# Three-term softmax denominators with five GpSimd sums a unit, and the waits of a key tile moved to its head

## What was changed

GpSimd makes five sums a unit: (0+1), (2+3), then tiles 4, 5 and 6 are added. Tile 7 of `probs` goes to TensorE as a third term of the denominators. `den_begin`, behind key tile 3, multiplies the second accumulator and tile 7; `DEN` itself, now behind key tile 4, multiplies the first accumulator. The counts of `t_add` follow, and what overwrites tile 7 waits for `DEN`. In a key tile, the wait of `fill_pair` on the row-maximum reductions stands ahead of `scores`, `weighted` has no wait on the exponential of its own (that of `scores` covers it, but for the last tile of the last unit), and a pair of fills signals once instead of twice.

```diff
@@ -226,7 +226,7 @@
 
         PRO = [(-3, "T1"), (-3, "K0"), (-3, "K1"), (-2, "T1"), (-1, "T1")]
 
-        SLOT = {"K0": 1, "K1": 1, "T1": 2, "DEN": 3}
+        SLOT = {"K0": 1, "K1": 1, "T1": 2, "DEN": 4}
         BODY = []
         for lu in range(UNITS):
             names = {0: ["K0"], 1: ["K1"]}.get(lu % 4, []) if lu // 4 + 1 < GROUPS else []
@@ -245,7 +245,7 @@
 
             return {0: 4, 1: 5}[v] if v < 2 else misc_index(v - 3, "T1") + 1
 
-        ADDS = [1, 1, 2, 2, 3, 4, 5, 6]
+        ADDS = [1, 1, 2, 2, 3, 4, 5]
         YS_ALL = [16 + 16 * ((XTILES + 1 - h) // 2) for h in range(2)]
         YB_ALL = [16 * ((NT - 1 - r) // YR + 1) for r in range(YR)]
 
@@ -403,7 +403,10 @@
                 sp.wait_ge(t_cst[1], 16 + 16 * (units // 2))
                 if b:
                     sp.wait_ge(t_pv, 8 * (UNITS - 1) + tb + 1)
-                    sp.wait_ge(t_add, 6 * (UNITS - 1) + ADDS[tb])
+                    if tb < 7:
+                        sp.wait_ge(t_add, 5 * (UNITS - 1) + ADDS[tb])
+                    else:
+                        sp.wait_ge(t_misc, misc_index(UNITS, "DEN") + 1)
                 src = cd[P * b * 16:P * (b + 1) * 16, :].rearrange("(c s p) q -> s p c q", s=2, p=P)
                 sp.dma_start(ct[t], src[half, :, :, q0 * P:(q0 + 1) * P]).then_inc(o_ct[t], 16)
 
@@ -533,11 +536,11 @@
 
             for lu in range(UNITS):
                 u2 = lu % 2
-                for a, (first, kt) in enumerate([(0, 1), (2, 3), (None, 4), (None, 5), (None, 6), (None, 7)]):
+                for a, (first, kt) in enumerate([(0, 1), (2, 3), (None, 4), (None, 5), (None, 6)]):
                     pool.wait_ge(t_e, 8 * lu + kt + 1)
                     o = acc[:, u2, a % 2, :, :]
                     if first is None:
-                        pool.wait_ge(t_add, 6 * lu + a - 1)
+                        pool.wait_ge(t_add, 5 * lu + a - 1)
                         nc.gpsimd.tensor_tensor(o, o, probs[:, kt, :, :], ALU.add).then_inc(t_add, 1)
                     else:
                         if a == 0 and lu >= 2:
@@ -684,7 +687,10 @@
                     act.wait_ge(t_s, 8 * lu + kt + 1)
                     if lu:
                         act.wait_ge(t_pv, 8 * (lu - 1) + kt + 1)
-                        act.wait_ge(t_add, 6 * (lu - 1) + ADDS[kt])
+                        if kt < 7:
+                            act.wait_ge(t_add, 5 * (lu - 1) + ADDS[kt])
+                        else:
+                            act.wait_ge(t_misc, misc_index(lu, "DEN") + 1)
                     nc.scalar.activation(probs[:, kt, :, :], ps_s[:, :].rearrange("p (h q) -> p h q", h=2),
                                          ACT.Exp, scale=SCALE).then_inc(t_e, 1)
                     if kt == 0 and lu:
@@ -1170,8 +1176,24 @@
                 step(i * 2 + (NT + 2), 0, i * 16 + 32, lambda: e0, e1, lambda: slot_of(i * 2 + 3))
 
 
+            def den_sum(part, start=False, stop=False):
+
+                for e in range(2):
+                    for half in range(2):
+                        row = 32 * (2 * e + half)
+                        last = mm(ps_misc[row:row + 32, 0:QH // 2], ones[:, 0:32],
+                                  part[:, e, half * (QH // 2):(half + 1) * (QH // 2)], start=start, stop=stop)
+                return last
+
+            def den_begin(lu):
+
+                pe.wait_ge(t_miscev, misc_index(lu, "DEN"))
+                pe.wait_ge(t_add, 5 * (lu - 1) + 4)
+                den_sum(acc[:, (lu - 1) % 2, 1, :, :], start=True)
+                den_sum(probs[:, 7, :, :])
+
             def misc(lu, name):
-                if (lu, name) != PRO[0]:
+                if (lu, name) != PRO[0] and name != "DEN":
                     pe.wait_ge(t_miscev, misc_index(lu, name))
                 if name == "T1":
                     v = lu + 3
@@ -1179,15 +1201,8 @@
                     for j in range(QT):
                         last = tr(ps_misc[:, j * P:(j + 1) * P], q_nat[:, v % 4, j, :], ident)
                 elif name == "DEN":
-                    u = lu - 1
-                    pe.wait_ge(t_add, 6 * u + 6)
-                    for a in range(2):
-                        for e in range(2):
-                            for half in range(2):
-                                row = 32 * (2 * e + half)
-                                last = mm(ps_misc[row:row + 32, 0:QH // 2], ones[:, 0:32],
-                                          acc[:, u % 2, a, e, half * (QH // 2):(half + 1) * (QH // 2)],
-                                          start=a == 0, stop=a == 1)
+                    pe.wait_ge(t_add, 5 * (lu - 1) + 5)
+                    last = den_sum(acc[:, (lu - 1) % 2, 0, :, :], stop=True)
                 else:
                     k = int(name[1])
                     pe.wait_ge(t_k, 32 if lu < 0 else lu // 4 * 32 + 64)
@@ -1208,16 +1223,18 @@
                 if kt == 0:
                     pe.wait_ge(t_miscev, q_ready(v))
                 qt, kc = kt // 2, kt % 2
-                pe.wait_ge(t_red, 16 * v + 2 * kt - 2)
                 for e in range(2):
-                    mm(ps_f[kc][:, e * 512:(e + 1) * 512], QTs[e * ST:(e + 1) * ST, v % 4, qt * P:(qt + 1) * P],
-                       KT[e * ST:(e + 1) * ST, v // 4 % 2, kc * 512:(kc + 1) * 512], start=True, stop=True).then_inc(t_p1, 1)
+                    last = mm(ps_f[kc][:, e * 512:(e + 1) * 512], QTs[e * ST:(e + 1) * ST, v % 4, qt * P:(qt + 1) * P],
+                              KT[e * ST:(e + 1) * ST, v // 4 % 2, kc * 512:(kc + 1) * 512], start=True, stop=True)
+                last.then_inc(t_p1, 2)
 
             def scores(lu, kt):
+                if lu + 2 < UNITS:
+                    pe.wait_ge(t_red, 16 * (lu + 2) + 2 * kt - 2)
+                if kt == 0:
+                    pe.wait_ge(t_mx[lu % 2], 32 * (lu // 2 + 1))
                 if lu or kt:
                     pe.wait_ge(t_e, 8 * lu + kt)
-                if kt == 0:
-                    pe.wait_ge(t_mx[lu % 2], 32 * (lu // 2 + 1))
                 for e in range(2):
                     last = mm(ps_s[:, e * 512:(e + 1) * 512], KT[e * ST:(e + 1) * ST, lu // 4 % 2, kt * P:(kt + 1) * P],
                               QTs[e * ST:(e + 1) * ST, lu % 4, :], start=True, stop=True)
@@ -1225,7 +1242,8 @@
 
             def weighted(lu, kt):
 
-                pe.wait_ge(t_e, 8 * lu + kt + 1)
+                if lu == UNITS - 1 and kt == 7:
+                    pe.wait_ge(t_e, 8 * UNITS)
                 if kt == 0:
                     pe.wait_ge(t_v[lu // 4 % 2], lu // 8 * 16 + 16)
                     if lu == 0:
@@ -1271,6 +1289,8 @@
                         weighted(lu, kt - 1)
                     elif lu:
                         weighted(lu - 1, 7)
+                    if kt == 3 and lu:
+                        den_begin(lu)
                     for name in misc_of(lu, kt):
                         misc(lu, name)
             weighted(UNITS - 1, 7)
@@ -1278,6 +1298,7 @@
             pe.wait_ge(o_w, 16)
             for t in range(NT):
                 if t == LATE:
+                    den_begin(UNITS)
                     misc(UNITS, "DEN")
                 pe.wait_ge(o_ct[t], 16)
                 if t == 0:
```

## The program it belongs to

```python
xn = _layernorm(x)                                    # x: (2, 1024, 256), float32
# attention: 16 query heads of 16, 4 key/value heads (values of 64), rotary q and k
scores = einsum('bkgqd,bkld->bkgql', qg, k) / 16 ** 0.5
probs = softmax(scores, axis=-1)
ctx = einsum('bkgql,bkle->bkgqe', probs, v)
# feed-forward: a base SwiGLU and a top-2 mixture of 8 experts of 512 on the same xn
return x + ctx_all @ W_out + b_out + (moe(xn) + base(xn))
```

## The kernel as it stood

| what | value |
|---|---|
| median of 3 runs | 948.27 us (945.03 to 950.27) |
| the profiled execution: time, span | 946.16 us, 944.0 us |
| busy share of the span: PE, DVE, ACT, POOL | 94%, 67%, 47%, 67% |
| 450 to 600 us (attention): PE, DVE, ACT, POOL busy | 148.74, 114.29, 100.32, 146.01 of 150 us |
| 600 to 750 us (attention): PE, DVE, ACT, POOL busy | 148.87, 113.37, 99.39, 145.39 of 150 us |
| granted TensorE clock in both windows | 1.00 |
| one 128x1024 sum on GpSimd, lines L541, L546 | 2368 ns, 2363 ns |
| one 128x1024 exponential, L688 | 1022 ns |

### Its profile

One profiled execution on the slowest core, in us unless ns is written; L12 is line 12 of the kernel. 1 busy time (PEld: TensorE's weight loads), 2 busy tenths in 40 slices (PEclk: granted clock), 3 DMA queues, 4 the chain that ended last, 5 costly groups with the idle time before them and its releaser, 6 DMA issues.

```text
span 944.0 us, 15157 instructions
## 1 busy us (share of the span) xinstructions
PE 890.0 (94%) x4822; PEld 482.4 (51%) x4823; DVE 629.1 (67%) x994; ACT 440.6 (47%) x723; POOL 629.5 (67%) x374
## 2 busy tenths in 40 slices
PE   3787899999989999899999999999999999999998
PEld 2556788877868777533333333333333333332587
DVE  5857655545444667577778687777787777773675
ACT  1552222222223222366666666666666666667300
POOL 4450479743513000199999999999999999999700
PEclk9899999999999999999999999999999999999999
DMA  9986531133361112312121222122322423101472
GB/s 331 320 260 208 197 128 57 45 117 117 113 187 44 46 40 62 86 28 74 46 74 34 63 57 62 46 68 60 103 79 86 110 76 95 35 30 35 124 233 74
DMA packets 128910, 95.59 MB, mean 101 GB/s; under 512 B 33168, under 2 KB 119440, under 8 KB 128848
## 3 DMA queue, kind: packets, MB, share of 16 engines
q1 hardware_dynamic: 121008, 76.44, 27.3%
q0 software_dynamic: 4736, 14.68, 4.7%
q10 hardware_dynamic: 3104, 3.67, 1.1%
HBM read 55.05 MB, written 39.71 MB: 100 GB/s over the span
## 4 chain that ended last, share of the span: by engine, by line
PE 39%; POOL 29%; issue 18%; DVE 3%; DMA 2%; SPq 1%; ACT 1%; POOLq 0%; DVEq 0%; ACTq 0%
POOL big L541 15%; POOL big L546 14%; PE ps_f L1091 10%; PE ps L1112 9%; PE ps_s L1091 4%; PE ps_f L1288 3%; PE ps_s L1288 3%; PE ps L1236 3%; PE ps_f L1098 2%; DMA xt_in<-xd 2%; PE ps L1203 1%; PE ps_s L1222 1%; PE ps_s L1073 1%; ACT big L688 1%; PE ps_f L1213 1%
## 5 line engine op out<-in xcount | busy, mean ns | idle before, releaser
L925 DVE TENSOR_REDUCE mpart<-ps_f 128x2 f32<-128x1024 f32 x240 | 288.4, 1211 | 109.1 <-PE ps_f L1213 102.5
L688 ACT ACTIVATE big<-ps_s 128x1024 f32<-128x1024 f32 x256 | 261.7, 1022 | 123.0 <-PE ps_s L1222 106.2
L541 POOL TENSOR_TENSOR big<-big 128x1024 f32<-128x1024 f32 x128 | 298.8, 2367 | 0.5
L1236 PE MATMUL ps<-big,mid 128*64 128x512 f32 x1024 | 276.1, 617 | 4.1 <-ACT r_eq L663 0.4
L546 POOL TENSOR_TENSOR big<-big 128x1024 f32<-128x1024 f32 x64 | 150.9, 2363 | 114.9 <-ACT big L688 114.7
L1222 PEld LDWEIGHTS ps_s<-QT_r,KT_r 64*128 64x128 f32 x512 | 47.6, 183 | 169.5 <-ACT big L688 149.4
L1222 PE MATMUL ps_s<-QT_r,KT_r 64*128 64x512 f32 x512 | 127.6, 495 | 2.1 <-ACT big L688 0.9
L1236 PEld LDWEIGHTS ps<-big,mid 128*64 128x64 f32 x1024 | 51.5, 134 | 97.5 <-issue 96.5
L1213 PE MATMUL ps_f<-KT_r,QT_r 64*128 64x512 f32 x480 | 95.1, 393 | 0.0
L1091 PE MATMUL ps_f<-big_r,xT_hi 128*128 x232 | 76.8, 412 | 0.0
L1112 PE MATMUL ps<-big_r,wrk_r 128*128 x312 | 62.1, 298 | 6.5 <-issue 3.2
(11 more groups left out here) (160 smaller groups left out, 1293.8 us busy)
## 6 DMA issues: line engine op xcount, KB each, us to landing
qd<-big SPq DMA_DIRECT2D x16, 512.0 KB, 4.0
mid<-qd SPq DMA_DIRECT2D x32, 256.0 KB, 2.9
cd<-big SPq DMA_DIRECT2D x32, 256.0 KB, 2.1
big<-cd SPq DMA_DIRECT2D x14, 512.0 KB, 5.4
xt_in<-xd SPq DMA_DIRECT2D x39, 128.0 KB, 2.0
yd<-wrk SPq DMA_DIRECT2D x39, 128.0 KB, 1.7
big<-L_ffn_expert_gate_up SPq DMA_DIRECT2D x4, 1024.0 KB, 5.9
big<-L_ffn_expert_gate_up POOLq DMA_DIRECT2D x4, 1024.0 KB, 6.3
```

What stands on the lines that cost most here:

```text
L541: nc.gpsimd.tensor_tensor(o, o, probs[:, kt, :, :], ALU.add).then_inc(t_add, 1)
L688: nc.scalar.activation(probs[:, kt, :, :], ps_s[:, :].rearrange("p (h q) -> p h q", h=2), ACT.Exp, scale=SCALE).then_inc(t_e, 1)
L925: V.tensor_reduce(mpart[:, v % 2, 4 * qt:4 * qt + 4].rearrange("p (e k) -> p e k", k=2)[:, :, kc], ps_f[kc][:, :].rearrange("p (e k) -> p ...
L1236: last = mm(ps_ctx[e * DV:(e + 1) * DV, :], v_nat[:, lu // 4 % 2, kt, :], probs[:, kt, e, :], start=kt == 0, stop=kt == 7)
```

## Timing with the edit

The kernel now needs 2.2% more time.

The changed kernel takes 967.99 us (median of 4 runs, 967.08 to 969.82), against 946.9 us for the kernel before in the same session (4 runs, 945.03 to 950.27; the 948.27 us above is the median of three of them). The ratio is 1.0222, 95% interval 1.0198 to 1.0247: slower by 21.1 us.

The account below looks back on a forecast made before the run. The prediction took a loop of TensorE and ScalarE to bound attention, with TensorE alone setting 105 tiles. The third term's 15.5 us minus 15.8 us from the waits gave -0.3 us, near 948 us, range 936 to 961 us.

Parts of the forecast that it names:

- GpSimd is off the path, and its relief gives nothing: In attention, GpSimd's last sum ends 2.30 us before the denominators start, so removing about 2.36 us a unit gives nothing.
- The third term lies on TensorE's path: In the denominators, two terms cost 1.00 us of TensorE, so a third adds 0.50 us, in 31 units 15.5 us.
- The waits inside a tile give back 0.15 us in 105 tiles, 15.8 us: Weight loads of the weighted values idle 0.36 us; loading at once behind the fill regains 0.15 us where TensorE sets the tile.
- way to faster: The weight loads of the weighted values gain 0.25 us instead of 0.15 us, giving 938 us; chance of faster 0.35.
- strongest way to slower: Idle weight loads come from the change of operands, nothing returns, third term stands alone: 964 us; chance of slower 0.34.
- Plain tiles are set by the loop through the exponential, which is untouched, and stay at 1.67 us: In plain key tiles, the loop from scores through exponential to next scores is untouched, so they stay at 1.67 us.

## Review

### Why the prediction was wrong

The forecast was no change, 948 us; the kernel became slower by 21.1 us, to 967.99 us. The main cause is the third term of the denominators: it is work of TensorE, which showed no slack for it (a unit took 0.56 us more). With the third term and the five sums alone, and every wait in its old place, the kernel took 965.0 us against 948.03 us, 17.0 of the 21.1 us. About 3.5 us more come from the wait on the row-maximum reductions, now written ahead of the wait of the scores on the exponential: moved alone it gave 951.48 us against 948.03 us (ratio 1.0048, interval 1.0029 to 1.0066).

Point by point:

- **GpSimd is off the path, and its relief gives nothing: right.** It was busy 97% of the attention stretch, had 29% of the page's chain of waits, and its work of a unit (six sums of 2.37 us and 0.97 us for an indirect DMA, 15.2 us) was as long as the unit, 15.16 us. What told the truth were the waits on its results. Its last sum ended 2.30 us before the denominators started. ScalarE's exponentials wait for its sums too, before they overwrite a tile, and the profile before puts idle time of ScalarE down to them (16.2 us from 450 to 850 us, 25 waits); but the exponential of such a row started 0.54 us behind its scores (609.58 to 610.12), as the one of the plain tile of the earlier trace rows (606.24 to 606.78), for which the trace names no such wait. With five sums and only two terms (tile 7 left out of the denominators) GpSimd was busy 124.45 instead of 145.39 us of 150 us, and the unit stayed at 15.16 us and the kernel at 946.43 us against 948.03 us (ratio 0.9987, interval 0.997 to 1.0004). The 97% belonged to an engine that did not limit, as this run shows, so its slack had to be read from who waits for it.

- **The third term lies on TensorE's path: right, its size too small.** Foreseen were 0.50 us a unit, half of the 1.00 us that two terms take, 15.5 us in all. It takes 0.57 us (615.50 to 616.07 in the trace after), 17.7 us in 31 units. The 1.00 us was not two equal halves: with all three terms in one group behind key tile 4 the group took 1.43 us, the unit 15.59 instead of 15.72 us, and the kernel 960.42 us, beside a kernel before of 949.02 us. So a term is 0.43 us, and starting a group behind the weighted values 0.14 us. The change split the denominators into two groups and paid the start twice.

- **The waits inside a tile give back 0.15 us in 105 tiles, 15.8 us: this is the step that failed.** It took part of the idle 0.36 us of the weight loads of the weighted values for a price of their wait; no row gave the 0.15 us, nor the 0.25 us of its way to faster. With that wait dropped alone, the idle time was still 0.36 us, the tile still 1.67 us, and the kernel took 947.07 us against 948.03 us (ratio 0.999, interval 0.9975 to 1.0005). The semaphore had reached its value before: the scores of the same tile had waited for the same exponential, and started 0.66 us ahead of these loads (606.24 and 606.90). Without this credit the sum would have been 948 + 15.5 = 964 us. The prediction named this as its strongest way to slower, but ended its range at 961 us.

  In the trace of the kernel before, the weight loads of the fill (scores for the row maxima), on 64 rows, start at 606.35, 0.11 us behind those of the scores and while the scores run, but those of the values, on all 128 rows, start at 606.90, 0.33 us behind the matmuls of the fill (606.57). The four weight loads of the values all take the same 128 rows and are over after 0.20 us, at 607.10, while the first of their matmuls, recorded with 0.64 us from 606.90, still run. No run here changed the rows, and what the 0.36 us are stays open.

- **Plain tiles are set by the loop through the exponential, which is untouched, and stay at 1.67 us: wrong.** In the kernel before TensorE's own work set them. Their scores started 1.01 us behind the weight load of the values (606.90 to 607.91), just as the denominators did (616.04 to 617.05), which wait for no exponential. The loop by itself was shorter: in the last two units, which have no fills and no reductions, scores started 0.05 us behind the end of the exponential instead of 0.11 us, and the tile took 1.61 us (867.33 to 868.94).

  Nor was the loop untouched. The change wrote the wait on the reductions ahead of the wait of the scores on the exponential, and in key tile 0 the wait on the row maxima too. Both had been met: the reduction that the scores of 603.04 in the kernel after wait for ended 1.3 us before. Units 1 to 29 of that trace have 232 key tiles. In 117 of them the matmul of the scores started 0.14 us behind the end of the exponential, and in all 117 it stood 0.03 us behind its weight load, though the reductions had been met 0.96 us before it or earlier; in the other 115, 99 of them with transposes or denominators ahead, it started 0.24 us or more behind the exponential, and in none of them 0.03 us behind its weight load. The loop became 0.53 us from scores to exponential (603.08 to 603.61), 1.02 us, and 0.15 us to the next scores (604.63 to 604.78), 1.70 us. The loop set these tiles: the 0.14 us are the same in all 117, and in key tile 0 of the last two units, which have no fills, while the distance from the weight load of the values went from 1.01 us in the kernel before to 1.04 or 1.05 us. By the timelines a unit took 0.11 us more than with the third term alone (15.83 and 15.72 us). The tile with the first group of denominators (behind key tile 3) stayed at 2.67 us, and the one with transposes of queries at 2.26 us. With the reductions' wait moved alone it was 146 of 232 tiles, a unit 15.30 us and the kernel 951.48 us.

  What counted was not the number of waits but which is written first. In these traces the first stands on the weight load of the scores itself (255 that wait for the exponential in the kernel before; 240 for the reductions and 2 for the row maxima with the wait moved), the others in a separate semaphore instruction ahead of it (32 for the row maxima before; 241 for the exponential with the wait moved). In the kernel before, the exponential's wait was the first, and key tile 0 had a second one too (on the row maxima, from unit 1 on met 6.7 us before or earlier), without any shift: in the units with fills the tile ahead of it took 1.67 us. With the reductions' wait moved, the exponential's wait stood in the separate instruction, and 153 of 256 matmuls stood 0.03 us behind their weight load; in the last two units only those of key tile 0 did, where the wait on the row maxima still came first (0.15 us from the end of the exponential to the matmul, and 0.05 us in the tile behind it). Key tile 0 of unit 31 shows the order by itself: with the same two waits the matmul started 0.05 us behind the exponential in the kernel before, where that wait is written first, and 0.15 us behind it where it is written last. Why the other order costs 0.09 us between exponential and matmul (0.145 beside 0.052 us in the two traces) stays open, and for the wait on the reductions no run changed only its order.

The parts add up: 17.0 us and 3.5 us from the two runs are 20.5 us beside the 21.1 us measured. By the timelines it is 0.56 us a unit for the third term alone and 0.14 us for the moved wait, 0.70 us together, beside 0.67 us in the kernel after.

### What to carry to other kernels

Before work is moved away from a busy engine, find who waits for its last result and for how long that result had been there: here it was ready 2.30 us early, and one sum of 2.36 us less in each unit gave nothing that the interval shows (946.43 us against 948.03 us), while the 0.56 us that the third term added to TensorE was paid in each of the 31 units (17.0 us). The already met wait ahead of the weighted values cost nothing that the interval shows (947.07 us without it, 948.03 us with it). At the head of the loop through the exponential the order of the waits counted. In key tile 0 of unit 31, with the same two waits, the matmul started 0.05 us behind the exponential where its wait was written first, and 0.15 us behind it where it was written last, and the tile ahead took 1.61 and 1.71 us. In the units with fills, where TensorE's own work took 1.67 us, the plain tiles became 1.70 us, 0.03 us longer. So keep the wait that ends last first, and the others where the engine has other work in hand: the tile with denominators took 2.67 us with either place of the reductions' wait. If work must be added to TensorE, put it into a group that exists: a group of its own cost 0.14 us more here.

### What the runs showed of the hardware that was not expected

- The idle 0.36 us of TensorE ahead of the weight loads of the weighted values is the same with and without a wait there.
- Of several waits ahead of the scores, the first written stands on the weight load and the others in a separate semaphore instruction (241 of these wait for the exponential with the wait moved, none in the kernel before). With the wait on the exponential on the weight load, the scores started 0.05 us behind the end of the exponential in 11 of the 16 key tiles of the last two units; with it in the separate instruction their matmul started 0.14 us behind (1.70 instead of 1.67 us a tile). A second wait, met 6.7 us before or earlier and written behind it, shifted nothing (1.67 us).
- The denominator matmuls cost 0.43 us for each term of eight instructions, and 0.14 us for each group behind the weighted values: 0.57, 1.00 and 1.43 us for one, two and three terms.
